# A twelve-block decoder on eight cores: the linear attention's two lanes one after the other, and the last end of the sign layer moved into the quaternion block

**Profiler page.** How to read it: one execution, slowest core, us unless ns; L and a number is a source line. 1 busy time by engine, 2 the same in 40 slices (tenths; PEclk the granted TensorE clock), 3 DMA queues, 4 the chain that set the end, 5 groups by cost and what they waited for, 6 DMA issues and landing times. The chain is left out here.

```text
span 790.7 us, 10452 instructions; the slowest of 8 cores (784.7 to 790.7 us)
## 1 busy us (share of the span) xinstructions
PE 631.2 (80%) x3495; PEld 437.5 (55%) x3495; DVE 486.7 (62%) x1398; ACT 323.7 (41%) x762; POOL 243.5 (31%) x284
## 2 busy tenths in 40 slices
PE   5688998899679689999959867686975893789663
PEld 3565544578467675555549756463444672457421
DVE  4966452556389978778461489557556473681445
ACT  4434445444254147777423243335521221425332
POOL 4950100211400125455223379330212354300030
PEclk9878999999789889999869965698895997699795
DMA  7502100000000008000000240034000201000000
GB/s 179 171 0 68 41 0 1 1 0 1 1 0 1 1 19 262 1 0 1 1 0 1 64 152 0 1 90 69 1 1 10 73 28 47 0 1 3 1 0 8
DMA packets 14282, 25.70 MB, mean 33 GB/s; under 512 B 2980, under 2 KB 11332, under 8 KB 13204
## 3 DMA queue, kind: packets, MB, share of 16 engines
q1 hardware_dynamic: 13492, 23.50, 10.9%
q0 software_dynamic: 736, 1.53, 0.6%
HBM read 20.23 MB, written 2.68 MB: 29 GB/s over the span
## 5 line engine op out<-in xcount | busy, mean ns | idle before, releaser
L318 POOL TENSOR_TENSOR stats<-stats,minus_half 128x4 f32<-128x4 f32 (+2 forms) x36 | 34.4, 982 | 207.8 <-DVE stats L576 94.3
L2434 POOL TENSOR_TENSOR prob<-prob,inv 128x385 f32<-128x385 f32 (+1 forms) x48 | 41.8, 872 | 44.1 <-DVE inv L2414 44.0
L1418 DVE TENSOR_REDUCE nmax<-psum 128x4 f32<-128x308 f32 x64 | 28.8, 475 | 27.4 <-PE psum L1244 25.3
L2301 PE MATMUL psum<-QK,XT 128*128 128x385 f32 (+1 forms) x96 | 42.3, 532 | 1.8 <-POOL prob L2428 1.4
L1378 ACT ACTIVATE in_L2w<-psum 128x512 f32<-128x512 f32 (+1 forms) x48 | 28.0, 595 | 32.4 <-PE psum L1276 32.0
L2325 PE MATMUL psum<-pT,in_L2w 128*128 128x512 f32 (+1 forms) x80 | 40.4, 593 | 0.0
L1808 PE MATMUL psum<-h_parts,signs 128*128 128x512 f32 x160 | 39.5, 399 | 0.7 <-ACT XT L554 0.7
L2406 DVE TENSOR_REDUCE nmax<-psum 128x5 f32<-128x385 f32 (+1 forms) x48 | 27.8, 580 | 16.2 <-PE psum L2301 16.2
L1808 PEld LDWEIGHTS psum<-h_parts,signs 128*128 128x128 f32 x160 | 29.6, 188 | 7.5 <-ACT XT L554 1.0
L2378 ACT ACTIVATE pT<-psum 128x384 f32<-128x384 f32 (+1 forms) x48 | 26.0, 546 | 16.7 <-PE psum L2311 9.1
L2311 PEld LDWEIGHTS psum<-in_const,prob 128*128 128x128 f32 x160 | 19.8, 140 | 22.8 <-issue 16.0
(11 more groups left out here) (688 smaller groups left out, 1750.3 us busy)
## 6 DMA issues: line engine op xcount, KB each, us to landing
in_L2w<-in_L2w_dram SPq DMA_DIRECT2D x2, 2048.0 KB, 13.2
query_parts<-q_half SPq DMA_DIRECT2D x32, 64.0 KB, 2.0
in_L1wi<-in_L1wi_dram SPq DMA_DIRECT2D x1, 2048.0 KB, 10.4
in_L1wo<-in_L1wo_dram SPq DMA_DIRECT2D x1, 2048.0 KB, 15.9
in_L1wi<-b_rows SPq DMA_DIRECT2D x1, 2048.0 KB, 10.0
in_L<-in_L_dram SPq DMA_DIRECT2D x1, 1988.0 KB, 14.1
in_L<-in_L_dram SPq DMA_DIRECT2D x1, 1280.0 KB, 18.9
in_L<-in_L_dram SPq DMA_DIRECT2D x1, 1028.0 KB, 17.1
```

Of the source, the lines that this page charges most:

```text
L318: pool.tensor_tensor(st[j][0:n_rows, 0:tiles, 9], st[j][0:n_rows, 0:tiles, 8], k.half[0:n_rows, 0:tiles], ALU.pow).then_inc(S["ln_rs"], 1)
L1418: dve.tensor_reduce(nmax[j % 2][:, t, HG * g:HG * g + HG], bank(n % 2)[:, 0:SC].rearrange("p (h n) -> p h n", n=CTX), AX.X, ALU.max, negat ...
L2301: pe.matmul(scored(u), XT[j][:, t * P:(t + 1) * P], QK[:, FIRST[hg]:FIRST[hg + 1], j, :], start=True, stop=True).then_inc(S["scores"], 1)
L2434: pool.tensor_tensor(prob[u % R], prob[u % R], rep(inv[u % R], 2, CTX), ALU.mult).then_inc(S["norm"], 1)
```

**Old kernel.**

- median of 3 runs: 790.7 us (790.33 to 792.49)
- the profiled execution: 792.49 us, span of its slowest core 790.7 us
- spans of the 8 cores: 784.7 to 790.7 us
- mean granted TensorE clock, by core: 0.858 to 0.866 of full
- TensorE matmul busy: 631.2 us (80%)
- VectorE busy: 486.7 us (62%)
- ScalarE busy: 323.7 us (41%)
- GpSimd busy: 243.5 us (31%)

**Computes.**

```python
def _L0_ffn_ref(x, k0, k1, k2, s0, s1, s2):          # the sign layer, block 3
    h = jnp.concatenate([x, -x], axis=-1)
    h = s0 * _conn_dense(k0, h)                       # weights are +1 or -1
    h = jax.nn.relu(h) * 2
    h = s1 * _conn_dense(k1, h)
    h = jax.nn.relu(h) * 2
    return s2 * _conn_dense(k2, h)

def _L1_attn_ref(x, Wk, bk, Wv, bv, ln_g, ln_b, Wo, bo):   # the quaternion block, block 4
    keys = (x @ Wk.T + bk).reshape(B, L, N_QUAT, 4)
    keys = keys / jnp.maximum(jnp.linalg.norm(keys, axis=-1, keepdims=True), NORM_EPS)
    values = (x @ Wv.T + bv).reshape(B, L, N_QUAT, 4)
    bound = quat_mul(values, keys)
    memory = jnp.cumsum(bound, axis=1)
    retrieved = quat_mul(memory, quat_conj(keys)).reshape(B, L, D)
    retrieved = retrieved / jnp.sqrt(positions)[None, :, None]
    ...
    return x + (normed @ Wo.T + bo)

def _L2_attn_ref(x, ...):                              # linear attention, block 7
    xn = layer_norm(x, ln1_w, ln1_b)
    q, k, v = ...                                      # 16 heads of 8
    q = jax.nn.elu(q) + 1.0
    k = jax.nn.elu(k) + 1.0
    kv = jnp.einsum('bhnd,bhne->bnde', k, v)           # a sum over heads, per token
    qkv = jnp.einsum('bhnd,bnde->bhne', q, kv)
    qk = jnp.einsum('bhnd,bnd->bhn', q, k.sum(axis=1))
    attn = (qkv / qk[..., None]).transpose(0, 2, 1, 3).reshape(B, N, C) @ o_w.T + o_b
    x = x + attn
    xn2 = layer_norm(x, ln2_w, ln2_b)
    h = jax.nn.gelu(xn2 @ fc_w.T + fc_b, approximate=False)
    return x + (h @ proj_w.T + proj_b)

x = _layernorm(x + _L0_ffn_ref(x, ...), axis=-1)
x = _layernorm(x + _L1_attn_ref(x, ...), axis=-1)
...
x = _layernorm(x + _L2_attn_ref(x, ...), axis=-1)
```

**Modification.** The sign layer leaves its last lane's end out: `CarriedEnd` runs it in the quaternion block, whose products of lanes 0 to 2 stand ahead of it in part and whose key and value work is put in pairs of lanes. The product of lane 2 moves one place forward in the sign layer's last lane. The linear attention takes the tiles of lane 0 first and then those of lane 1. Lane 0's output product and second layer norm stand inside lane 1's rounds, its feed-forward ahead of lane 1's output on TensorE, and `fc` and `proj` products alternate. The attention's biases of lane 1 and the bias of `proj` become matmuls of one row, and ScalarE rather than VectorE reads lane 1's z and V from PSUM. The diff, cut to its core:

```diff
+class CarriedEnd:
...
+        self.yT = k.carried.outT
+        self.S, counts = k.carried_signals("ln_var ln_rs end_y end_x end_xT end_done")
+        before = counts["ln_var"] - 1
+        assert all(count == before + 1 for count in counts.values())
+        self.count = before + 1
+        own = lambda j: bank
+        self.end = LaneEnd(k, self.S, {self.j: k.carried_stats}, io, y=own, xT=own, in_place=True, first=self.j - before)
...
+    def turn_y(self, pe):
+        for t in range(self.io.nt):
+            ins = pe.transpose(self.bank[:, t * P:(t + 1) * P], self.yT[:, t * P:(t + 1) * P], self.k.w["ident"])
+        ins.then_inc(self.S["end_y"], 1)
...
     order = x(0) + x(1) + h1(0)
     for j in L:
-        order += [("h2", j, 0)] + h1(j + 1) + x(j + 2) + [("h2", j, 1)]
-        order += ([("y", j - 1, 0)] if j > 0 else []) + [("h2", j, 2), ("h2", j, 3)]
+        y = [("y", j - 1, 0)] if j > 0 else []
+        if j < L[-1]:
+            order += [("h2", j, 0)] + h1(j + 1) + x(j + 2) + [("h2", j, 1)] + y + [("h2", j, 2), ("h2", j, 3)]
+        else:
+            order += [("h2", j, 0)] + y + [("h2", j, 1), ("h2", j, 2), ("h2", j, 3)]
     order += [("none", 0, 0), ("y", L[-1], 0)]
...
+                        to = yT if j != carried_end.j else carried_end.yT
+                        act.activation(to, y_bank(j), ACT.Copy, scale=k.scale_size[:, 1:2]).then_inc(S["yT"], 1)
...
+                carried.turn_y(pe)
+                for j in L[:-1]:
+                    keys_and_values(j)
+                carried.turn_x(pe)
...
-                folds(0, fold.vo_from)
+                folds(0, 2)
+                carried.wait(pe, "end_done")
+                keys_and_values(carried.j)
+                folds(2, fold.vo_from)
...
+                squares(0)
+                carried.copy_x(act)
+                for j in L[1:-1]:
+                    squares(j)
+                for j in L[:-1]:
+                    roots(j)
+                squares(L[-1])
+                roots(L[-1])
...
+                carried.vector(dve, c, 0, 1, 2, 3)
...
+                def squared_norms(lanes):
+                    for j in lanes:
+                        dve.wait_ge(S["sq"], j + 1)
+                        n[j] = c.mark(dve.tensor_reduce(n2[j][:, :], by_quaternion(sq[j]), AX.X, ALU.add))
+                    for j in lanes:
                         c.wait(n[j])
-                        n[j] = c.mark(dve.tensor_tensor(root[j][:, :], a[j][:, :], b[j][:, :], ALU.mult))
-                for j in L:
-                    c.wait(n[j])
-                    n[j] = c.mark(dve.tensor_scalar(root[j][:, :], root[j][:, :], -0.5, 1.5, ALU.mult, ALU.add))
-                for j in L:
-                    c.wait(n[j])
-                    n[j] = c.mark(dve.tensor_tensor(n2[j][:, :], root[j][:, :], inv[j][:, :], ALU.mult))
-                for j in L:
-                    c.wait(n[j])
-                    dve.tensor_tensor(key[j][:, :, :], key[j][:, :, :], rep(n2[j][:, :], 1, 4),
-                                      ALU.mult).then_inc(S["normed"], 1)
-                dve.wait_ge(S["normed"], len(L))
+                        dve.tensor_scalar(n2[j][:, :], n2[j][:, :], 1e-24, None, ALU.max).then_inc(S["norm2"], 1)
...
+                def inverse_roots(lanes):
+                    for j in lanes:
+                        dve.wait_ge(S["root"], j + 1)
+                        n[j] = c.mark(dve.reciprocal(inv[j][:, :], root[j][:, :]))
+                def unit_keys(lanes):
+                    for a, b in ((inv, inv), (root, n2)):
...
+                key_and_value(0)
+                carried.vector(dve, c, 4)
+                key_and_value(1)
+                key_and_value(2)
+                squared_norms(L[0:2])
+                squared_norms(L[2:3])
+                key_and_value(3)
+                inverse_roots(L[0:2])
+                squared_norms(L[3:])
+                unit_keys(L[0:2])
+                dve.wait_ge(S["normed"], 2)
...
                 quaternion_product(dve, c, L[0:2], values, kq, prod, bound, S["bound"])
+                inverse_roots(L[2:])
+                unit_keys(L[2:])
+                dve.wait_ge(S["normed"], len(L))
                 dve.wait_ge(S["bound"], 2)
                 quaternion_product(dve, c, L[2:], values, kq, prod, bound, S["bound"])
...
+                carried.gpsimd(pool)
+                pool.memset(fold.spaced, 0.0).then_inc(S["zeros"], 1)
                 c.link(pool.tensor_scalar(half_bias, half_bias, 0.5, None, ALU.mult))
+                carried.wait(pool, "end_xT")
...
         def queries_by_sums(eng, i, share):
-            t, j = i // 2, i % 2
+            j, t, ring = i // NT, i % NT, i % 2
             a, b = SHARE[share]
             source = queries if share == "dve" else z
             q = source[j][:, t, a * DH:b * DH].rearrange("p (h d) -> p h d", d=DH)
-            return eng.tensor_tensor(inner[j][:, a:b, :, :], rep(q, 2, VW),
-                                     rep(kv[j][:, :, :], 1, b - a), ALU.mult)
+            return eng.tensor_tensor(inner[ring][:, a:b, :, :], rep(q, 2, VW),
+                                     rep(kv[ring][:, :, :], 1, b - a), ALU.mult)
...
+        NORMALISED_AT = NT + 2
...
+                for t in range(NT):
+                    ins = pe.matmul(ps[0][:, t, 0:3 * D], XT[0][:, t * P:(t + 1) * P], weights[:, :],
+                                    start=True, stop=True)
+                ins.then_inc(S["qkv_ps"], 1)
+                def bias_first(t):
+                    pe.matmul(ps[1][:, t, 0:3 * D], w["ones"][0:1, :], biases[0:1, :], start=True, stop=False)
+                for t in (0, 1, 3):
+                    bias_first(t)
+                carried.tensor(pe)
+                carried.wait(pe, "done")
+                bias_first(2)
+                for t in range(NT):
+                    ins = pe.matmul(ps[1][:, t, 0:3 * D], XT[1][:, t * P:(t + 1) * P], weights[:, :],
+                                    start=False, stop=True)
+                ins.then_inc(S["qkv_ps"], 1)
+                pe.wait_ge(S["qk"], 1)
                 latent.tensor_turn(pe)
                 following.tensor_keys(pe)
+                table.tensor_turn(pe)
+                pe.wait_ge(S["qk"], 2)
                 latent.tensor_project(pe)
+                table.tensor_rest(pe)
+                def output(j):
+                    pe.wait_ge(S["attn"], NT * (j + 1))
                     for t in range(NT):
                         ins = pe.transpose(ps[j][:, 0, t * P:(t + 1) * P], attn[j][:, t, :], w["ident"])
                     ins.then_inc(S["a_ps"], 1)
                     pe.wait_ge(S["aT"], j + 1)
                     for t in range(NT):
                         ins = pe.matmul(ps[j][:, 2, t * P:(t + 1) * P], xnT[j][:, t * P:(t + 1) * P], w["o2"],
                                         start=True, stop=True)
                     ins.then_inc(S["o_tok"], 1)
+                def feed_forward(j):
                     pe.wait_ge(S["n2"], j + 1)
                     for t in range(NT):
                         ins = pe.transpose(ps[j][:, 0, t * P:(t + 1) * P], xn[j][:, t, :], w["ident"])
                     ins.then_inc(S["n2_ps"], 1)
+                    pe.matmul(ps[j][:, 2, :], w["ones"][0:1, :], rep(w["proj_b_row"][0:1, :], 1, NT), start=True, stop=False)
+                    pe.wait_ge(S["n2T"], j + 1)
+                    for f in range(FC + 1):
+                        if f < FC:
+                            if f >= 2:
+                                pe.wait_ge(S["h"], FC * j + f - 1)
+                            pe.matmul(fc_bank(j, f), w["fc"][:, f * P:(f + 1) * P], xnT[j][:, :],
+                                      start=True, stop=True).then_inc(S["fc_ps"], 1)
+                        if f >= 1:
+                            pe.wait_ge(S["h"], FC * j + f)
+                            for t in range(NT):
+                                ins = pe.matmul(ps[j][:, 2, t * P:(t + 1) * P], hT[j][:, f - 1, t * P:(t + 1) * P],
+                                                w["proj"][:, (f - 1) * P:f * P], start=False, stop=(f == FC and t == NT - 1))
                     ins.then_inc(S["y"], 1)
+                following.tensor_keys_read(pe)
+                output(0)
+                following.tensor_values(pe)
+                table.tensor_rows(pe)
+                feed_forward(0)
+                output(1)
                 ends[0].tensor(pe)
+                feed_forward(1)
...
+                def keep_queries(j):
                     act.wait_ge(S["qk"], j + 1)
                     act.activation(queries[j], z[j][:, :, 0:D], ACT.Copy).then_inc(S["q_in"], 1)
+                act.wait_ge(S["z"], 1)
+                act.activation(ez[0][:, :, :], z[0][:, :, :], ACT.Exp)
+                act.activation(rz[0][:, :, :], z[0][:, :, :], ACT.Relu).then_inc(S["expz"], 1)
+                carried.scalar(act)
+                keep_queries(0)
```

(142 more changed lines are left out.)

164 lines of the change are left out of this document (39 added, 125 removed).

**Predicted.** It took waits of the bounding engines as the limit: VectorE idle before the quaternion block's key sums, VectorE and GpSimd full in the linear attention's rounds. Gains of 6.5 and 6, together 12.5 us of 790.7, gave about 778.5 us, range 773 to 785.

**Effect.** The edit cost 1.1% of the run time.

The changed kernel takes 800.8 us in its profiled execution; its median over 12 executions is 801.96 us beside 791.95 us for the kernel before. The ratio is 1.011 with a 95% interval of 1.0087 to 1.0133: slower, by 1.1%.

A forecast was written before the change was run, and what follows sets the result against it.

The forecast's parts named there:

- its terms, 6.5 and 6 from 790.7: Gains of 6.5 us around the quaternion block's start and 6 us in the linear attention, off 790.7 us.
- The first part gives 6.5 us.: Sign layer's end into quaternion block: filling VectorE's 6.21 us idle time and a little of the short waits gains 6.5 us.
- The first outer product comes about 4 us earlier.: Linear attention: lane 0 needs nothing of the carried lane, so the first outer product comes about 4 us earlier.
- The rounds take in 5.6 us of VectorE's work and end 1.6 us later.: Linear attention's rounds: about 5.6 us of moved VectorE work, with the start 4 us earlier, ends them 1.6 us later.
- Half of the feed-forward's products, 7.8 us, leave the end.: Behind the linear attention's rounds: lane 0's half of the feed-forward's 8.14 and 7.41 us of products moves under the rounds.
- The strongest way to the other side, 794 us.: Linear attention and quaternion block: some 5 us lost in each of two waits, nothing won in the third; 794 us.
- the chance of 0.03: Whole kernel: the chance given to the change being slower, beside 0.94 for faster by over 0.3%.

The follow-up runs named there:

- pool_waits: The changed kernel with GpSimd held before its first product of the queries until VectorE has made lane 1's positive part: 800.15 us, ratio 1.0163.
- all_three: The changed kernel with the table's 64 products ahead of the contexts, pool_waits' wait, and the carried lane's normalising before lane 0's positive part: 792.12, 792.25, 792.62 us.
- norm_early: all_three with the latent contexts normalised in round 0 before lane 1's positive part, GpSimd waiting for that: linear attention 80.3 us, no comparable whole time.

**Why the prediction was wrong.**

It forecast 778.5 us, faster (its terms, 6.5 and 6 from 790.7, give 778.2); the kernel measured slower by 1.1% (interval 0.9 to 1.3%). The main cause is a chain of waits, worth 6.8 us: VectorE's normalising of the latent contexts was moved from ahead of the linear attention's rounds into them, 64 small products that GpSimd needs still stood behind it in TensorE's order, and so GpSimd stood still for 9.13 us and VectorE for 7.91. With it, and with moved instructions of VectorE that stood still beside GpSimd, the rounds, forecast to end 1.6 us later, ended 18.5 us later within the block, while what stands behind them grew only 5 us shorter. The block went from 77.3 to 90.8 us. By the runs the 13.5 us fall into three parts:

- **6.8 us: a wait that the new order made.** TensorE has 64 small products for the next block's expert table, whose result GpSimd takes up in round 6. They stand behind the turning of the latent contexts, as before the change, but VectorE now normalises these in round 1 and no longer ahead of the rounds. TensorE was idle for 12.76 us, the products began 31.2 us into the block instead of 18.1, GpSimd stood for 9.13 us and VectorE for 7.91. With those products put first, and ScalarE's order to match, the block took 84.0 us instead of 90.8, and the kernel 793.2 and 794.3 us.
- **3.7 us: VectorE standing still under GpSimd.** With the wait gone, three pieces were put where GpSimd runs none of its inner and outer products, and GpSimd held back by waits for two of them: lane 1's positive part (4.90 us beside them, 1.23 clear of them in pool_waits and all_three, 1.61 in norm_early), the carried lane's normalising (5.72 and 1.10) and the contexts' normalising (1.79 to 3.83 beside them, 0.65 in two rows clear of them). The block then took 80.3 us instead of 84.0. The first two pieces alone brought it to 83.5; what each is worth by itself was not measured. The reductions of the rounds, which read one operand, took 1.34 us under GpSimd, and the last one, beside an idle GpSimd, took 1.34 as well. So what grew beside GpSimd's inner and outer products in the changed kernel are a `scalar_tensor_tensor` and `tensor_scalar` instructions (besides the pieces named, lane 0's statistics step took 1.75 us for 0.17). Three other kinds did not: the reductions, the batch-norm statistics (four in 0.88 us at 494.58 beside both products, and in 0.87 at 514.25 beside an idle GpSimd) and VectorE's own inner product, whose queries are in PSUM (0.82 us at 467.93 beside an outer product, 0.82 at 502.04 beside an idle GpSimd). The held-up instructions end with or behind one of GpSimd's: the contexts' first normalising took 1.55 us from 469.15, 0.07 us past the outer product that ended at 470.63, and the second 0.32. GpSimd lost nothing by it: its outer product beside the positive part took 2.60 us, where the others took 2.60 to 2.64. The order of the starts does not settle why: the positive part has its start at 460.58, 0.02 us ahead of GpSimd's inner product at 460.60, and was held up all the same.
- **3.0 us: what is left** (80.3 against 77.3). No run isolates it, but the rows place it. In that last kernel the rounds end 6.8 us later in the block than before the change (54.1 against 47.3), and what stands behind them is 3.8 us shorter (26.2 against 30.0). In the rounds the moved pieces still took 7.8 us of VectorE, and the first outer product came 2.2 us earlier in the block instead of 4; behind them lane 1's output waited 4.6 us for lane 0's feed-forward. Some standing still is in it too: lane 0's statistics step of 128x4 took 1.74 us beside GpSimd's work and 0.17 beside an idle one.

Point by point:

- *The first part gives 6.5 us.* The mechanism held: VectorE's idle time ahead of the first key sum fell from 6.21 to 1.21 us, and the three blocks up to the linear attention are 5.5 us shorter. With this part alone the kernel took 786.2 us, 0.8% or some 6 us faster (interval 0.6 to 1.0%). The term of 6.5 was at most 1 us too large. The idle time was not all filled: 1.21 us stayed there, and 3.05 us stand ahead of the last lane's addition.
- *The first outer product comes about 4 us earlier.* It came 3.2 us earlier in the block.
- *The rounds take in 5.6 us of VectorE's work and end 1.6 us later.* This is the step that failed. The pieces that it names (lane 1's positive part, lane 0's addition, statistics, normalising and second addition) took 11.1 us of VectorE in the changed kernel, 460.58 to 465.40, 493.87 to 497.57, 498.83 to 500.78 and 503.27 to 503.87. Where GpSimd has no inner or outer product to run such pieces take 4.9 us in these traces, so the 5.6 us had no room for VectorE standing still. And it counted VectorE's work alone. It did not name the contexts' normalising, which the change also moved into the rounds, nor follow what this releases: TensorE waited for it, with GpSimd's input queued behind. The rounds ended 18.5 us later.
- *Half of the feed-forward's products, 7.8 us, leave the end.* This failed too. Behind the rounds 25.0 us were left of 30.0. Before, both lanes' products ran in one stretch from 506.1 to 523.5, 17.4 us, and the 16 large ones took 8.14 us, 0.51 each, at a granted clock of 0.87 from 508 to 516. After, each lane's stood alone: 501.0 to 513.4 and 520.3 to 533.3, 12.4 and 13.0 us, each with its first four large products slow (3.78 us for four, then 1.02 for two); the granted clock was 0.50 of full speed from 501.0 to 507.5 and from 520.3 to 527.1, and 0.95 from 507.5 to 513.3. Lane 1's output began at 513.26, though its input was ready at 509.59, because TensorE was still in lane 0's feed-forward. With the waits taken out (the kernel of 80.3 us), an order that runs lane 0's feed-forward behind the rounds instead of under them cost 0.5 us, not 7.8: the second lane then came at full speed (1.98 us for the same four, at a granted clock of 1.00). With this order both lanes' feed-forwards stand behind the rounds, and all that stands there takes 26.6 us; so most of the shortening from 30.0 us does not come from hiding lane 0's. Which of the other edits gives it (products of `fc` and `proj` that alternate, lane 0's output and norm taken forward) was not tried. TensorE's granted clock by window shows the two pictures. Before, then after (columns: window, its length, busy time and count of PE, PEld, DVE, ACT and POOL, the granted clock, the share and GB/s of DMA):

```profile
499.20:509.20 10.00, 4.61 (x20) 3.34 (x20) 7.51 (x32) 1.69 (x3) 3.48 (x3) 0.67 0.00 0
509.20:519.20 10.00, 10.00 (x43) 5.87 (x42) 0.00 (x0) 6.65 (x9) 1.81 (x2) 0.95 0.00 0
```

```profile
503.60:513.60 10.00, 10.00 (x45) 6.43 (x44) 6.09 (x12) 3.36 (x5) 1.25 (x1) 0.78 0.00 0
513.60:523.60 10.00, 5.85 (x22) 3.19 (x21) 8.30 (x36) 2.15 (x3) 4.47 (x5) 0.73 0.00 1
523.60:533.60 10.00, 9.68 (x40) 6.34 (x40) 0.22 (x1) 2.75 (x4) 0.00 (x0) 0.75 0.00 0
```

  One long busy stretch got 0.95 of full speed in its main window; the two short ones had 0.78 and 0.75, with a window of 5.85 us of work at 0.73 between them.
- *The strongest way to the other side, 794 us.* It named VectorE standing at lane 0's normalising for GpSimd's root, lane 1's output behind lane 0's feed-forward, and folding in the quaternion block as the end. The first is not there: VectorE went from a reduction to lane 0's normalising at 498.83 with no idle time. The second is (513.26 after 509.59, 3.7 us). The third is not: the first part gained. The largest cost, GpSimd's wait for the table, was not among them, and the chance of 0.03 was far too small for a change that reorders the work of all four engines.

**What to carry to other kernels.**

When work is moved into a stretch in which two engines are full, follow each moved instruction to what it releases on a third engine, and from there to the next queue in program order: here 0.56 us of normalising, taken from ahead of the rounds into round 1, kept 64 products and then both full engines waiting. Price moved work on VectorE beside GpSimd by a row of the same operation that overlaps GpSimd's instructions, not by one beside an idle GpSimd: here the positive part took 4.90 us for 1.23, and a reduction 1.34 in both places. And count overlapped TensorE work by what it takes in its new place: two short bursts after pauses ran slower than one long one (12.4 and 13.0 us against 17.4 for both, with a granted clock of 0.50 for the first 6.5 and 6.8 us of the two and for the first 3.9 us of the one), and hiding the first was worth half a microsecond.

**What the runs showed of the hardware that was not expected.**

- One instruction of VectorE was held up by more than one of GpSimd's: the positive part of 1.23 us took 4.90, across an inner product of 1.23 us and an outer product of 2.60, and ended 1.08 us behind the second. The carried lane's four `tensor_scalar` did otherwise. They took 5.72 us for 1.10 beside the two outer products (452.09 to 454.73 and 454.69 to 457.30), but one of them came through between these; the two middle ones ended 0.08 us behind one outer product each, and the first and the last took 0.33:

```profile
452.18 2.63 DVE L504 TENSOR_SCALAR X<-X,carried_lane_stats 128x128 f32<-128x128 f32 x1
454.73 2.65 DVE L504 TENSOR_SCALAR X<-X,carried_lane_stats 128x128 f32<-128x128 f32 x1
```

  Why the one gets a turn between two instructions of GpSimd and the other does not was not tried.
- Holding GpSimd back by a wait freed VectorE at once (4.90 to 1.23 us) and yet moved the end of the rounds by 1.4 us and the block by 0.4 only; the next such instruction took part of the blow (1.79 to 3.80 us).
- A matmul of one row, 1x512 in float32 and two instructions in the trace, added to each feed-forward as its bias, took 2.07 us at a granted clock of 0.50 and 1.12 us at 1.00.
